# Head-pair scores of the first layer as one product each over stacked rows, a merged prologue, and finer attend steps

## The chip, the cores and the metric

The kernel runs on 1 core of one Trainium2 chip. The metric is the device time of one execution in microseconds (us), the median of several runs. TensorE is called PE here, VectorE DVE, ScalarE ACT, GpSimd POOL and SyncE SP. SP computes nothing in this kernel; it issues DMAs.

## What is computed

Two cross-attention layers run one after the other over x, which has 4 batches of 1024 rows and 320 features. The context has 64 rows of 192 features in each batch.

```python
# layer 0: 20 heads of 16 features, 64 keys
q = heads(x @ Wq); k = heads(ctx @ Wk); v = heads(ctx @ Wv)
out = softmax(q k^T / sqrt(16)) v
x = out @ Wo + bo + x
# layer 1: 8 heads of 40 features, 60 keys; the last 4 context rows give an attention over channels
hs = mha(x @ Wq, enc @ Wk, enc @ Wv)                 # 60 keys
ca_q1 = einsum('btc,th->bch', ca, Wq_ca)[:, indices] # one row for each of 192 channels, repeated to 1024
ca_hs = mha(mha(ca_q1, x, x) @ Wq, ca @ Wk_ca, ca @ Wv_ca)
x = (hs + ca_hs) @ Wout + b_out + x
```

## The kernel before

Features lie on partitions and rows of x on the free axis. A batch is done in two halves of 512 rows, s = 0 and s = 1, so layer 0 has 8 halves, u = 2b + s. Products of fp32 precision are made of two fp32r parts, high (H) and low (L): W·x is WH·xH + WL·xH + WH·xL.

Layer 0, for one half. `project0` makes q in three tiles of 128 features (t = 0, 1, 2; the 64 features of the last tile stand there twice, and its upper 64 rows carry the low part). `maxima0` makes the high-part scores with queries on partitions, and DVE takes each head's maximum from them. `shift0` transposes these maxima into `maxT`, and ACT copies that to `nmaxT0`. `attend0` then makes, for each of the 10 pairs of heads, a tile `sT` of 128 (two heads of 64 keys) x 512 rows. Its key operands `KB0H` and `KB0L` are 128 rows deep with zeros outside the pair's 16-feature heads. The products in `products` (L956), accumulated in one bank, are:

```python
parts = ([(kh, q0H[:, t]), (kh, q0L[:, t]), (kl, q0H[:, t])] if t < 2 else
         [(kh, q0H[:, t]), (kl, q0H[:, t])])
products(R0, b, ("sT", s, p), P, parts + [(ones0[:, p], nmaxT0[:])])
```

ACT takes the exponential of each `sT` tile into `P0` (4 slots). `pv` makes the values of up to four pairs (L1027) and their sums (L1032). `reciprocals0`, `normalize0`, `split_o0` and `output0` end the half. Layer 1 has the same steps with names ending in 1, and after the second half of a batch its attention over channels: `channel_maxima` (24 products, each reduced by DVE), `channel_shift`, `channel_values`, `channel_end`, and the small chain `tokens`, `tokens_back`, `token_scores`, `token_softmax`, `spread`, `final`.

Every engine runs its instructions in one written order. `PRELUDE` lists the steps of batch 0 that come ahead of the loop, and `STEADY` those of one loop turn, in which batch b's second half and channel attention (ahead = 0) are interleaved with batch b+1's layer 0 and first half (ahead = 1). Each engine runs the part of a listed step that is its own and skips steps without one. `ATTEND0` cuts `attend0` into 5 steps. Layer 0 has a ring of three PSUM banks, layer 1 another of three: a product waits (`wait_free`) until the reader of the third product before it is done, and `wait_read` waits for a given tile's reader.

`prologue` is a block of its own, ahead of the layers. It loads all weights, makes the keys, values and token products of all batches in 27 fills (PE into one of four banks, DVE out of it), and stores them in DRAM scratch. SP's last wait is for these stores, and only then do the layers start. Batch by batch, `load0` (POOL's DMAs) and `load1` (SP's DMAs) fetch keys and values back, and POOL spreads them into block form in `blocks0` and `blocks1` (L597). SP also copies rows of layer 1's q to `GS` (`project1`, L558), three copies of 32 rows each.

## Time and profile before

| what | value |
|---|---|
| median of 3 runs (786.53 to 791.39) | 789.1 us |
| the profiled execution's own time | 788.78 us |
| its span, first to last instruction | 787.1 us |
| PE busy in matmuls | 683.1 us (87%) |
| DVE, ACT, POOL busy | 335.3, 273.0, 109.4 us |
| mean granted TensorE clock | 0.925 of full speed |
| ACT's exponential of one layer-0 tile, 80 of them | 596 ns mean |
| layers' first matmul after the prologue | 59.83 us |

The span is one profiled execution. A busy figure is the union of an engine's instructions. Matmuls overlap each other in the pipeline, so the distance from start to start tells what one costs on PE, and its duration doesn't.

### The profile page before, as it was taken

The page shows a single profiled execution, that of the slowest core. Times are in us where ns is not written, and L with a number is a line of the kernel's source. Part 1 is how long each engine was busy: PE and PEld are TensorE (multiplying, and loading weights), DVE is VectorE, ACT ScalarE, POOL GpSimd, SP SyncE. Part 2 cuts the span into 40 slices and gives each one's busy share as a digit, 9 for nine tenths or more (in the row PEclk, how much of TensorE's full clock was granted, in tenths as well). Part 3 has the DMA queues.
Part 4 walks back from the last instruction along what each step waited for, and adds up shares of the span by engine and source line. Part 5 has one row for each costly group of instructions (what it writes and reads, how often), then busy time and mean ns, then how long its engine had stood idle before and what let it go on. Part 6 is the DMA issues. An engine that isn't in the chain of part 4 may idle for free.

```text
span 787.1 us, 10999 instructions
## 1 busy us (share of the span) xinstructions
PE 683.1 (87%) x4150; PEld 473.3 (60%) x4150; DVE 335.3 (43%) x599; ACT 273.0 (35%) x513; POOL 109.4 (14%) x109
## 2 busy tenths in 40 slices
PE   4917889999999989898989989899989988988795
PEld 4604566677566666566657656575756666665463
DVE  4414055073744343354663344255562444254603
ACT  1031324434315534243333534342334434232061
POOL 7137200013001003032001003040010003000000
PEclk9767889989999999999998999999998999998787
DMA  9471001001000003101000013001000012000001
GB/s 287 147 218 57 1 1 51 1 19 51 1 1 1 1 1 117 41 20 51 1 1 1 1 34 116 9 27 44 1 1 1 1 50 67 1 11 0 1 1 67
DMA packets 21293, 29.56 MB, mean 38 GB/s; under 512 B 10467, under 2 KB 13219, under 8 KB 21248
## 3 DMA queue, kind: packets, MB, share of 16 engines
q1 hardware_dynamic: 18736, 20.45, 8.5%
q0 software_dynamic: 2512, 8.44, 3.1%
q8 instruction: 37, 0.61, 0.3%
q14 instruction: 8, 0.07, 0.0%
HBM read 17.52 MB, written 9.76 MB: 35 GB/s over the span
## 4 chain that ended last, share of the span: by engine, by line
issue 48%; PE 25%; POOL 8%; DVE 8%; ACT 2%; POOLq 0%; DMA 0%; DVEq 0%; ACTq 0%; SPq 0%
PE bank L956 19%; POOL XL L623 2%; PE bank L1177 2%; DVE cmax L892 1%; POOL XH L626 1%; DVE o L812 1%; POOL CAS_sb L597 1%; POOL KB0L_sb L597 1%; POOL KB0H_sb L597 1%; DVE nmax L849 1%; ACT q0H L669 1%; DVE PO L868 1%; DVE nmax L783 1%; PE bank L1027 1%; PE bank L1130 1%
## 5 line engine op out<-in xcount | busy, mean ns | idle before, releaser
L662 ACT ACTIVATE P<-bank 128x512 f32<-128x512 f32 x80 | 45.7, 596 | 102.2 <-PE bank L1032 71.5
L734 ACT ACTIVATE PO<-bank 128x384 f32<-128x384 f32 x128 | 54.5, 497 | 46.5 <-PE bank L956 46.1
L892 DVE TENSOR_REDUCE cmax<-bank 128x1 f32<-128x512 f32 x96 | 59.5, 677 | 24.4 <-PE bank L956 24.4
L1177 PE MATMUL bank<-PO,X1N_sb 128*64 128x192 f32 x512 | 57.6, 365 | 0.0
L783 DVE TENSOR_REDUCE nmax<-bank 128x8 f32<-128x512 f32 x64 | 40.2, 681 | 23.6 <-PE bank L956 23.5
L956 PE MATMUL bank<-nmaxT,ones_sb 128*128 128x512 f32 x112 | 45.9, 410 | 0.0
L1177 PEld LDWEIGHTS bank<-PO,X1N_sb 128*64 128x64 f32 x512 | 35.9, 149 | 16.3 <-issue 9.6
L956 PE MATMUL bank<-GS_sb,CAS_sb 96*128 96x512 f32 x96 | 37.7, 464 | 5.2 <-DVE cmax L892 4.2
L623 POOL TENSOR_TENSOR XL<-X_sb,XH 128x1024 fp32r<-128x1024 f32 x8 | 18.8, 2353 | 163.9 <-ACT XH L639 163.7
L956 PE MATMUL bank<-XH,Wq0H 128*128 128x512 f32 x72 | 26.7, 427 | 17.1 <-ACT XH L639 17.1
L956 PE MATMUL bank<-CAS_sb,GS_sb 97*128 97x384 f32 x128 | 38.8, 404 | 3.0 <-DMA CAS_sb<-cmaxT 2.3
L829 DVE SCALAR_TENSOR_TENSOR X_sb<-bank,bo_sb,X_sb 128x512 f32<-128x512 f32 x24 | 18.0, 749 | 53.3 <-PE bank L956 53.2
L956 PE MATMUL bank<-PO,V_sb 128*128 128x512 f32 x80 | 37.2, 606 | 3.8 <-ACT PO L705 2.1
L956 PE MATMUL bank<-q0H,Wo0H 128*128 128x512 f32 x72 | 29.1, 462 | 11.2 <-ACT q0H L669 11.2
L956 PE MATMUL bank<-q0H,KB0H_sb 128*128 128x512 f32 x80 | 34.2, 427 | 3.6 <-issue 2.8
L841 DVE TENSOR_TENSOR q1L<-bank,q1H 128x512 fp32r<-128x512 f32 x24 | 16.6, 692 | 46.1 <-ACT q1H L688 46.1
L855 DVE RECIPROCAL rec<-bank 128x128 f32<-128x128 f32 x8 | 7.7, 957 | 63.9 <-PE bank L1130 63.9
L956 PE MATMUL bank<-q0H,KB0L_sb 128*128 128x512 f32 x80 | 33.6, 420 | 0.0
L597 POOL TENSOR_TENSOR KB1H_sb<-KT,mKB_sb 128x256 fp32r<-128x256 f32 (+1 forms) x12 | 6.5, 543 | 193.4 <-DMA VW_sb<-scratch_VW 192.7
L956 PEld LDWEIGHTS bank<-CAS_sb,GS_sb 97*128 97x128 f32 x128 | 23.7, 206 | 15.9 <-issue 6.6
L705 ACT ACTIVATE PO<-bank 128x512 f32<-128x512 f32 x32 | 19.2, 599 | 36.4 <-PE bank L956 36.4
L646 ACT CAST q0H<-bank 128x512 fp32r<-128x512 f32 x24 | 14.1, 586 | 49.9 <-PE bank L956 49.9
(174 smaller groups left out, 1351.5 us busy)
## 6 DMA issues: line engine op xcount, KB each, us to landing
X_sb<-in_xT POOLq DMA_DIRECT2D x8, 768.0 KB, 4.9
out_T<-x1T SPq DMA_DIRECT2D x8, 512.0 KB, 2.9
scratch_V<-pV SPq DMA_DIRECT2D x1, 1280.0 KB, 7.6
V_sb<-scratch_V SPq DMA_DIRECT2D x4, 320.0 KB, 3.1
GS_sb<-q1H SPq DMA_DIRECT2D x16, 64.0 KB, 2.0
out_T<-x1T SPq DMA_DIRECT2D x8, 128.0 KB, 2.8
KT<-scratch_KT POOLq DMA_DIRECT2D x4, 192.0 KB, 2.6
KT<-scratch_KT SPq DMA_DIRECT2D x4, 192.0 KB, 2.6
```

What stands on the lines that cost most here:

```text
L597: nc.gpsimd.tensor_tensor(dst, x, y, ALU.mult).then_inc(ready, 1)
L623: nc.gpsimd.tensor_tensor(XL[:], X[:, 0:2, half(s)], XH[:, 0:2].bitcast(F32), ALU.subtract)\
L646: nc.scalar.copy(q0H[:, t], R0.bank("q", s, t)[:]).then_inc(q0_hi, 1)
L662: R0.read(nc.scalar.activation(P0[:, i % SLOTS], R0.bank("sT", s, i)[:], ACT.Exp, scale=SCALE0), "sT", s, i)
L705: R1.read(nc.scalar.activation(P1[:, p], R1.bank("sT", s, p)[:], ACT.Exp, scale=SCALE1), "sT", s, p)
L734: R1.read(nc.scalar.activation(PCA[:, n % CSLOTS], R1.bank("csT", p, kt)[:, 0:PC], ACT.Exp, scale=SCALE1), "csT", p, kt)
L783: R0.read(nc.vector.tensor_reduce(nmax0[:, qt, 8 * t:8 * t + 8], R0.bank("max", s, qt, t)[:].rearrange("p (h k) -> p h k", k=NK), axis=AX. ...
L829: R0.read(nc.vector.scalar_tensor_tensor(x, R0.bank("wo", s, t)[:], bo0[:, t:t + 1], x, ALU.add, ALU.add), "wo", s, t)
L841: R1.read(nc.vector.tensor_tensor(q1L[:, t], R1.bank("q", s, t)[:], q1H[:, t].bitcast(F32), ALU.subtract), "q", s, t)
L892: R1.read(nc.vector.tensor_reduce(cmax2[:, m, s:s + 1], R1.bank("cmax", m, s)[:], axis=AX.X, op=ALU.max), "cmax", m, s)
L956: last = nc.tensor.matmul(ring.bank(*name)[0:rows, 0:cols], lhsT, rhs, start=(i == 0), stop=(i == len(parts) - 1))
L1177: last = nc.tensor.matmul(sums1[64 * i:64 * i + 64, 0:C], X1N[:, kt, head:head + 64], PCA[:, n % CSLOTS, C * i:C * i + C], start=(kt == 0) ...
```

## The change

Layer 0's scores of a pair of heads become one product. The pair's 32 features of q are stacked in `QS0`: rows 0 to 31 the high part, 32 to 63 the low part, 64 to 95 the high part again, and rows 96 to 115 the negated maxima of the 20 heads. `KS0` is stacked to match: high keys, high keys, low keys, and the former `ones0` rows. The stack is laid out by SP's DMAs inside SBUF: for each pair three copies of 32 rows x 512, 30 in a half, and one copy that repeats the maxima for pairs 1 to 9 (20 rows x 9 x 512). `attend0` waits for all 30 copies before its first product, and for the repeated maxima before its second. `shift0` uses a product with the identity in place of a transpose and writes its result at partitions 96 to 115. `KB0L`, `nmaxT0` and `ones0` are gone. `load0` moves from POOL's queue to SP's, and fetches the stacked keys in 9 DMAs, beside the two of before. For batch 0 it first waits until the keys have been stored in scratch.

`prologue` is gone as a block. All its loads are issued by SP in one list (`LOADS`), and its fills become steps of `START`, which replaces `PRELUDE`: the keys of layer 0 and the query weights come first, and most context work stands between the first half's attend steps. The stores of layer 1's context follow in `store_context`; `context_done` waits for them. `load1` of batch 0 now comes after the second half's `project0`. `ATTEND0` has 7 steps in place of 5. In `STEADY` they are spread between the same steps of layer 1, and `tokens`, `tokens_back` and `token_scores` come after `shift0` of the second half, where they came before it.

```diff
-ATTEND0 = ([("sT", 0), ("sT", 1), ("sT", 2), ("sT", 3)], [("sT", 4), ("sT", 5), ("pv", 0)],
-           [("sT", 6), ("sT", 7)], [("sT", 8), ("sT", 9), ("pv", 1)], [("pv", 2)])
+ATTEND0 = ([("sT", 0), ("sT", 1), ("sT", 2)], [("sT", 3), ("sT", 4)], [("pv", 0), ("sT", 5)], [("sT", 6), ("sT", 7)],
+           [("sT", 8), ("pv", 1)], [("sT", 9)], [("pv", 2)])
+
+
+SEG = [slice(0, 32), slice(32, 64), slice(64, 96)]
...
+START = [("clear",), ("load_first",), ("keys", 0), ("store_keys",), ("split_query",), ("split0", 0, 0), ("load0", 0),
+         ("blocks0", 0), ("project0", 0, 0, 0), ("project0", 0, 0, 1), ("project0", 0, 0, 2), ("values0_of", 0),
+         ("tables", 0), ("split_weights", 0, "Wo0"), ("maxima0", 0, 0, 0), ("split0", 0, 1), ("keys", 1),
+         ("maxima0", 0, 0, 1), ("context_keys",), ("maxima0", 0, 0, 2), ("maxima0", 0, 0, 3), ("shift0", 0, 0),
+         ("tokens_split",), ("context_queries",), ("attend0", 0, 0, 0), ("context_values", 0), ("attend0", 0, 0, 1),
+         ("values0_of", 1), ("attend0", 0, 0, 2), ("context_values", 1), ("attend0", 0, 0, 3), ("values0_of", 2),
+         ("context_values", 2), ("attend0", 0, 0, 4), ("values0_of", 3), ("attend0", 0, 0, 5), ("context_values", 3),
+         ("store_context",), ("split_weights", 1, "W1"), ("attend0", 0, 0, 6), ("split_weights", 2, "W2"),
+         ("tables", 1), ("reciprocals0", 0, 0), ("normalize0", 0, 0), ("split_o0", 0, 0), ("output0", 0, 0, 0),
+         ("output0", 0, 0, 1), ("output0", 0, 0, 2), ("project0", 0, 1, 0), ("project0", 0, 1, 1),
+         ("project0", 0, 1, 2), ("context_done",), ("load1", 0), ("blocks1", 0), ("split1", 0, 0), ("maxima0", 0, 1, 0),
+         ("handover", 0, 0), ("project1", 0, 0, 0), ("maxima0", 0, 1, 1), ("project1", 0, 0, 1), ("maxima0", 0, 1, 2),
+         ("project1", 0, 0, 2), ("maxima0", 0, 1, 3), ("naturals", 0, 0, 0), ("naturals", 0, 0, 1), ("shift0", 0, 1),
+         ("naturals", 0, 0, 2), ("naturals", 0, 0, 3), ("maxima1", 0, 0, 0), ("maxima1", 0, 0, 1), ("maxima1", 0, 0, 2),
+         ("maxima1", 0, 0, 3), ("attend0", 0, 1, 0), ("shift1", 0, 0), ("attend0", 0, 1, 1), ("scores1", 0, 0, 0),
+         ("attend0", 0, 1, 2), ("scores1", 0, 0, 1), ("attend0", 0, 1, 3), ("scores1", 0, 0, 2), ("scores1", 0, 0, 3),
+         ("attend0", 0, 1, 4), ("values1", 0, 0), ("reciprocals1", 0, 0), ("attend0", 0, 1, 5), ("attend0", 0, 1, 6),
+         ("reciprocals0", 0, 1), ("normalize0", 0, 1), ("split_o0", 0, 1), ("normalize1", 0, 0), ("split_o1", 0, 0),
+         ("output0", 0, 1, 0), ("output0", 0, 1, 1), ("output0", 0, 1, 2), ("split1", 0, 1), ("output1", 0, 0, 0),
+         ("output1", 0, 0, 1), ("output1", 0, 0, 2)]
...
           ("split_o1", 0, 1), ("channel_maxima", 0, 3), ("attend0", 1, 0, 0), ("output1", 0, 1, 0),
-          ("output1", 0, 1, 1), ("output1", 0, 1, 2), ("channel_maxima", 0, 4), ("attend0", 1, 0, 1),
+          ("attend0", 1, 0, 1), ("channel_maxima", 0, 4), ("attend0", 1, 0, 2), ("output1", 0, 1, 1),
+          ("channel_maxima", 0, 5), ("attend0", 1, 0, 3), ("output1", 0, 1, 2), ("channel_maxima", 0, 6),
+          ("channel_maxima", 0, 7), ("attend0", 1, 0, 4), ("channel_maxima", 0, 8), ("channel_maxima", 0, 9),
+          ("attend0", 1, 0, 5), ("channel_maxima", 0, 10), ("channel_maxima", 0, 11), ("split0", 1, 1),
...
+          ("maxima0", 1, 1, 0), ("channel_values", 0, 8), ("channel_values", 0, 9), ("maxima0", 1, 1, 1),
+          ("channel_values", 0, 10), ("channel_values", 0, 11), ("maxima0", 1, 1, 2), ("maxima0", 1, 1, 3),
+          ("channel_end", 0), ("shift0", 1, 1), ("tokens", 0), ("attend0", 1, 1, 0), ("tokens_back", 0),
+          ("attend0", 1, 1, 1), ("token_scores", 0), ("attend0", 1, 1, 2), ("token_softmax", 0), ("attend0", 1, 1, 3),
+          ("spread", 0), ("final", 0, 0), ("attend0", 1, 1, 4), ("final", 0, 1), ("project1", 1, 0, 0),
+          ("attend0", 1, 1, 5), ("project1", 1, 0, 1), ("handover", 1, 0), ("load1", 1), ("attend0", 1, 1, 6),
+          ("project1", 1, 0, 2), ("reciprocals0", 1, 1), ("naturals", 1, 0, 0), ("naturals", 1, 0, 1),
...
 CMAX_PARTS = 12
+KEY_FILLS = 3
+FILLS = 15 + 3 * B
+
+
+
+LOADS = (("keys", ("ctxD", "Wk0")), ("x0", ("X",)), ("query", ("Wq0",)), ("first", ("mKB0", "Wv0", "mV0", "ident", "bo0")),
+         ("attend", ("ones0", "OH0", "E0", "Wo0")), ("x1", ("X",)), ("context", ("Wk1", "m8", "Wkca", "Wvca")),
+         ("values", ("Wq1T", "Wv1", "mV1", "W2", "tok")),
+         ("second", ("W1", "ones1", "mKB1", "mCAS", "OH1", "E1", "bo1", "EX")))
 CONSTS = ("bo0", "bo1", "ident", "OH0", "OH1", "E0", "E1", "mKB0", "mKB1", "mCAS")
-
...
+            def load_first():
+                for group, names in LOADS:
+                    for k in names:
+                        if k == "X":
+                            s = int(group[1])
+                            sp.dma_start(X[:, :, half(s)], a["xT"][:, :, half(s)]).then_inc(here[group], 16)
+                            continue
+                        if k in ("ones0", "ones1"):
+                            sp.wait_ge(cleared, 2)
+                        dst = home[k][SHIFT] if k == "ones0" else home[k][0:H1] if k == "ones1" else home[k][:]
+                        sp.dma_start(dst, a[k]).then_inc(here[group], 16)
+
...
+            def store_keys():
+                sp.wait_ge(fill_read, KEY_FILLS)
+                for b in range(B):
+                    for part in range(2):
+                        sp.dma_start(scr["KT"][b, 0, :, part], kT[0][part][:, :, b].bitcast(F32))\
+                            .then_inc(keys_stored, 16)
+
+            def load0(b):
+                if isinstance(b, int) and b == 0:
+                    sp.wait_ge(keys_stored, 2 * B * 16)
+                else:
+                    R0.wait_before(sp, b, 0)
+                    sp.dma_start(KT0[:], keys_of(b, 0)[:, 0]).then_inc(pack0_here, 16)
+                    sp.dma_start(V0[:], scratch("V0", b)).then_inc(pack0_here, 16)
+                for seg, part in zip(SEG, (0, 0, 1)):
+                    k = keys_of(b, 0)[:, part].rearrange("(j i) t k -> i t j k", j=GROUP)
+                    for t in range(3):
+                        n = len(pairs_of(t))
+                        sp.dma_start(KTS[seg, GROUP * t:GROUP * t + n], k[:, t, 0:n]).then_inc(pack0_here, 16)
+
+            def project0(b, s, t):
+
+                R0.wait_read(sp, b, "q", s, t)
+                for j, p in enumerate(pairs_of(t)):
+                    r = slice(32 * j, 32 * j + 32)
+                    lo = q0L[r, t] if t < 2 else q0H[64 + 32 * j:96 + 32 * j, t]
+                    for seg, x in zip(SEG, (q0H[r, t], lo, q0H[r, t])):
+                        sp.dma_start(QS0[seg, p].bitcast(F32), x.bitcast(F32)).then_inc(stack_here, 16)
+
+            def shift0(b, s):
+                R0.wait_read(sp, b, "maxT", s)
+                sp.dma_start(QS0[SHIFT, 1:PAIRS0].bitcast(F32),
+                             QS0[SHIFT, 0].bitcast(F32).unsqueeze(1).to_broadcast([H0, PAIRS0 - 1, HALF]))\
+                    .then_inc(shift_here, 16)
+
...
+            def store_context():
+                sp.wait_ge(fill_read, 2 * KEY_FILLS + 1)
+                for part in range(2):
+                    for b in range(B):
+                        sp.dma_start(scr["KT"][b, 1, :, part], kT[1][part][:, :, b].bitcast(F32))\
+                            .then_inc(stored, 16)
+                sp.wait_ge(tok_ready, 2)
+                sp.dma_start(scr["TOK"].rearrange("b p c -> p b c"), tok[:].bitcast(F32)).then_inc(stored, 16)
+                sp.wait_ge(fill_read, FILLS)
+                sp.dma_start(scr["V0"][1:B].rearrange("b p f -> p b f"), eV0[:, 1:B]).then_inc(stored, 16)
+                sp.dma_start(scr["VW"].rearrange("b p f -> p b f"), eVW[:].bitcast(F32)).then_inc(stored, 16)
+                sp.dma_start(scr["V1"].rearrange("b p i f -> p b (i f)"), eV1[:].rearrange("p b i f -> p b (i f)"))\
+                    .then_inc(stored, 16)
+                for b in range(B):
+                    sp.dma_start(scr["A3"][b], eA3[:, :, b]).then_inc(stored, 16)
+
...
-                pool.wait_ge(pack0_here, b * 32 + 32)
                 tiles0 = (slice(0, 8), slice(8, 16), slice(16, H0))
-                build(blocks0_ready, b, key_blocks(KB0H, KT0[:, 0], mKB0, tiles0)
-                      + key_blocks(KB0L, KT0[:, 1], mKB0, tiles0))
+                if isinstance(b, int) and b == 0:
+                    pool.wait_ge(fill_read, KEY_FILLS)
+                    pool.wait_ge(here["first"], here_all["first"])
+                    pool.wait_ge(cleared_values, 1)
+                    for i, seg in enumerate(SEG):
+                        nc.gpsimd.tensor_copy(mKS[seg], mKB0[seg, 2 * i:2 * i + 2]).then_inc(mask_ready, 1)
+                        pool.wait_ge(mask_ready, i + 1)
+                    hi = kT[0][0][:, :, 0].bitcast(F32)
+                else:
+                    hi = KT0
+                    pool.wait_ge(pack0_here, b * 16 * 11 + 9 * 16)
+                for i, (dst, x, y) in enumerate(key_blocks(KB0H, hi, mKB0, tiles0)):
+                    nc.gpsimd.tensor_tensor(dst, x, y, ALU.mult).then_inc(blocks0_ready, 1)
+                    pool.wait_ge(blocks0_ready, b * 4 + (i + 1))
+                if isinstance(b, int) and b == 0:
+                    pool.wait_ge(pack0_here, 9 * 16)
+                nc.gpsimd.tensor_tensor(KS0[0:96].rearrange("r p (h k) -> r p h k", h=2),
+                                        KTS[:].unsqueeze(2).to_broadcast([96, PAIRS0, 2, NK]),
+                                        mKS[:].unsqueeze(1).unsqueeze(3).to_broadcast([96, PAIRS0, 2, NK]), ALU.mult)\
+                    .then_inc(blocks0_ready, 1)
+                pool.wait_ge(blocks0_ready, b * 4 + 4)
 
...
                 R0.wait_full(act, b, "maxT", s)
-                R0.read(nc.scalar.copy(nmaxT0[0:H0], R0.bank("maxT", s)[0:H0]), "maxT", s)
+                R0.read(nc.scalar.copy(QS0[SHIFT, 0], R0.bank("maxT", s)[SHIFT]), "maxT", s)
 
             def attend0(b, s, part):
...
-                    last = nc.tensor.transpose(R0.bank("maxT", s)[0:H0, P * qt:P * qt + P], nmax0[:, qt], ident[:])
+                    last = nc.tensor.matmul(R0.bank("maxT", s)[SHIFT, P * qt:P * qt + P], nmax0[:, qt], ident[:],
+                                            start=True, stop=True)
                 R0.filled(last, "maxT", s)
 
...
                     R0.wait_read(pe, b, "maxT", s)
+                    pe.wait_ge(stack_here, (u * 3 * PAIRS0 + 3 * PAIRS0) * 16)
+                    pe.wait_ge(blocks0_ready, b * 4 + 4)
+                    if isinstance(b, int) and b + s == 0:
+                        pe.wait_ge(here["attend"], here_all["attend"])
+                        pe.wait_ge(tables_ready, 1)
+                        pe.wait_ge(fill_read, KEY_FILLS + 1)
 
                 def scores(p):
-                    t = p // GROUP
-                    kh = KB0H[:, 2 * p:2 * p + 2].rearrange("p h k -> p (h k)")
-                    kl = KB0L[:, 2 * p:2 * p + 2].rearrange("p h k -> p (h k)")
-
-                    parts = ([(kh, q0H[:, t]), (kh, q0L[:, t]), (kl, q0H[:, t])] if t < 2 else
-                             [(kh, q0H[:, t]), (kl, q0H[:, t])])
-                    products(R0, b, ("sT", s, p), P, parts + [(ones0[:, p], nmaxT0[:])])
+                    if p == 1:
+                        pe.wait_ge(shift_here, u * 16 + 16)
+                    products(R0, b, ("sT", s, p), P, [(KS0[:, p], QS0[:, p])])
 
                 def values(t):
 
```

## Rows read from the trace of the kernel before

**Rows 1.** A window of 3.5 us: busy by engine (count), then PEclk, DMA share, GB/s.

```profile
460.00:463.50 3.50, 3.50 (x9) 2.71 (x9) 1.20 (x6) 0.74 (x2) 0.00 (x0) 0.51 0.00 0
```

**Rows 2.** Timeline of PE at two attend steps of batch 2: start us, duration us.

```profile
385.08 0.40 PE L956 MATMUL bank<-q0H,KB0H_sb 128*128 128x512 f32 x1
385.32 0.39 PE L956 MATMUL bank<-q0L,KB0H_sb 128*128 128x512 f32 x1
...
459.80 0.54 PE L956 MATMUL bank<-q0H,KB0H_sb 128*128 128x512 f32 x1 [0.71 <-issue]
460.13 0.63 PE L956 MATMUL bank<-q0L,KB0H_sb 128*128 128x512 f32 x1
460.56 0.63 PE L956 MATMUL bank<-q0H,KB0L_sb 128*128 128x512 f32 x1
```

**Rows 3.** Timeline of SP's queue: start us, time to issue.

```profile
8.80 19.12 SPq L262 DMA_DIRECT2D pro_ones<-in_ones  x2
27.97 10.82 SPq L268 DMA_DIRECT2D scratch_KT<-kT0H  x4
38.83 3.79 SPq L268 DMA_DIRECT2D scratch_KT<-kT0L  x4
...
125.99 0.63 SPq L558 DMA_DIRECT2D GS_sb<-q1H  x1
126.67 0.59 SPq L558 DMA_DIRECT2D GS_sb<-q1L  x1
```

**Rows 4.** DMA issues: count, KB each, median us to landing.

```profile
out_T<-x1T SPq DMA_DIRECT2D x8, 512.0 KB, 2.9
...
GS_sb<-q1H SPq DMA_DIRECT2D x16, 64.0 KB, 2.0
...
pro_EX<-in_EX SPq DMA_DIRECT2D x1, 388.0 KB
```

**Rows 5.** A window of the prologue, columns as in the first group.

```profile
32.00:36.00 4.00, 4.00 (x16) 2.65 (x15) 2.69 (x9) 0.00 (x0) 0.00 (x0) 1.00 0.06 27
```

**Rows 6.** Timeline of PE in the prologue's fills.

```profile
35.03 2.32 PE L331 MATMUL pbank<-pro_Wv,pro_ctxD 96*128 96x320 f32 x8
...
38.80 1.51 PE L331 MATMUL pbank<-pro_Wv,pro_ctxD 96*128 96x320 f32 x5
```

**Rows 7.** Timeline of batch 0, first half: first attend product, end of attend.

```profile
79.68 0.76 PE L956 MATMUL bank<-q0H,KB0H_sb 128*128 128x512 f32 x1 [0.71 <-issue]
```

```profile
98.63 0.96 DVE L798 RECIPROCAL rec<-bank 128x128 f32<-128x128 f32 x1 [20.73 <-PE bank L1032]
```

**Rows 8.** Timeline around the second half: DVE's first q read, PE's first maxima1.

```profile
116.40 1.29 DVE L774 TENSOR_TENSOR q0L<-bank,q0H 128x512 fp32r<-128x512 f32 x2
```

```profile
129.37 1.20 PE L1095 MATMUL bank<-KB1H_sb,q1H 128*128 128x192 f32 x9
```

**Rows 9.** Timeline of POOL, batch 0's blocks1.

```profile
77.28 1.78 POOL L597 TENSOR_TENSOR KB1H_sb<-KT,mKB_sb 128x256 fp32r<-128x256 f32 x3
...
81.00 2.75 POOL L597 TENSOR_TENSOR CAS_sb<-TOK_sb,mCAS_sb 96x1536 fp32r<-96x1536 f32 x1
```

**Rows 10.** Timeline of DVE, first reads of q, batch 2, both halves.

```profile
359.88 0.69 DVE L774 TENSOR_TENSOR q0L<-bank,q0H 128x512 fp32r<-128x512 f32 x1 [1.59 <-ACT q0H L646]
...
434.38 0.69 DVE L774 TENSOR_TENSOR q0L<-bank,q0H 128x512 fp32r<-128x512 f32 x1 [1.79 <-ACT q0H L646]
```

**Rows 11.** Timeline of ACT, the copy of the maxima, batch 2, first half.

```profile
382.23 0.58 ACT L650 CAST nmaxT<-bank 20x512 fp32r<-20x512 f32 x1 [1.52 <-PE bank L1000]
```

**Rows 12.** Timeline of DVE in the attend steps of batch 2, first half.

```profile
399.85 3.68 DVE L892 TENSOR_REDUCE cmax<-bank 128x1 f32<-128x512 f32 x6 [2.67 <-PE bank L956]
404.40 2.48 DVE L892 TENSOR_REDUCE cmax<-bank 128x1 f32<-128x512 f32 x4 [0.88 <-PE bank L956]
409.38 2.48 DVE L892 TENSOR_REDUCE cmax<-bank 128x1 f32<-128x512 f32 x4 [2.49 <-PE bank L956]
...
412.12 0.96 DVE L798 RECIPROCAL rec<-bank 128x128 f32<-128x128 f32 x1
```

470 lines of the change are left out of this document (243 added, 227 removed), and 20 rows, old and new, of tables (PRELUDE, STEADY).

## Prediction

> **What bounds the kernel now.** I read the page's busy shares first. PE is busy for 87% of the span, DVE for 43%, ACT for 35%, so outside the prologue the order of PE's instructions sets the time. The reader should then see at what price PE works. There are stretches at half clock: in one of 3.5 us in an attend step the granted clock is 0.51, which is 1.2 GHz [rows 1]. Start to start, a product of 512 columns costs 0.24 us at full clock and 0.43 us at half [rows 2]. A matmul's printed duration (0.40 or 0.63 us) includes its way through the array and is no price. The prologue is a different regime: the first layer matmul comes at 59.83 us, and until then queues and stores set the pace.
>
> **Products removed.** Pairs 0 to 7 lose three of four products, pairs 8 and 9 two of three: 8 x 3 + 2 x 2 = 28 in a half, 224 in all. At 0.24 us that is 6.7 us a half and 54 us in all. This is the most the edit can give. What it pays depends on what is late next.
>
> **What SP now does.** Each half it issues 30 copies of 32 rows, one after the other. The nearest rows are the copies of 32 rows to GS: 0.59 and 0.63 us each, starts 0.68 apart [rows 3], with 2.0 us to landing [rows 4]. I take 0.64 us for each, so 19.2 us of issuing and 21.2 us to the last landing. The copy that repeats the maxima moves 360 KB; the nearest row is 512 KB in 2.9 us, the other end the 2.0 us of 64 KB [rows 4]. I take 2.9 us, as its size is nearer.
>
> **START, to the first attend product.** The old prologue loads as many bytes. Its SP queue stood at one issue from 8.80 to 27.92 us, then at the first key stores, and had issued eight of them at 42.62 us [rows 3]. What it stood behind is EX: 388 KB [rows 4], for which nothing else is left in flight between 32 and 36 us, a DMA share of 0.06 (1 of 16 engines) at 27 GB/s [rows 5]. That makes 14.7 us for EX.
>
> The Trainium skill, "DMA: Bandwidth & Descriptors" (the section on why a DMA increments its semaphore by 16), says that a copy is spread over the largest number of engines up to 16 that divides its row count; 97 rows then go to one. The share of 0.06 agrees. It speaks against the change once more: the repeated maxima have 20 rows, so 10 engines, not 16. At 27 GB/s an engine would move its 18 rows of 2 KB in 1.4 us in place of 0.9, which would add some 0.5 us to each half's wait, 4 us to the sum.
>
> In the new list EX is the last load and SP's key stores for layer 0 come right behind it, on the same queue; everything of `load0`, `project0` and `shift0` queues behind these stores. So: stores issued at 43, landed at 45, nine stacked loads at some 0.5 us each to 49.5, thirty copies to 68.7, landed 70.7, repeated maxima 72.2 us. Before, the first product stands at 79.68 [rows 7]. That gains 7.5 us. Between there and the reciprocal at 98.63 [rows 7] now stand the context fills, 38.80 - 35.03 = 3.77 us for one batch [rows 6], three batches whole and one without its 0.9 us of values: +14.2. The 28 products go, 8 of them at half clock (the new wait is 40 us without work for PE, so that price stays for what comes first): -8.2, and +3.2 for the low clock on the fills and for exponentials now not covered. Sum of the first half: -7.5 + 14.2 - 8.2 + 3.2 = **+1.7, taken as +2**.
>
> **START, the second half.** DVE ends its first read of q at 117.1 (116.40 plus half of the two), and PE reaches maxima1 at 129.37 [rows 8], 12.3 us later. `load1` for batch 0 is now behind the 30 copies in SP's order. From the same q read: 19.2 us of copies, at most 3.2 for its five issues, 2.9 to landing, then POOL's blocks 1.78 + 1.78 + 2.75 = 6.3 [rows 9], 31.6 us. PE waits in order for these blocks, and `attend0` of the half stands behind them: **+19.3**. Bounds: 14 if an issue costs 0.47, 22 if it costs 0.7. The products of this half give 6.7, less 1.0 for the last value step right behind the last exponential (0.6 us and the way there) and 2.5 for half clock after the stall: **-3**.
>
> **A loop turn, first half (3 of them).** The q read ends at 360.6 [rows 10], so the stack is there at 381.8, while the first product stands at 385.08 [rows 2]: hidden, with 3.3 us to spare. The maxima are copied by 382.81 [rows 11] and their repeats land 0.1 + 2.9 later, at 385.8; the second product could start at 385.3. I take 1.0 us of wait (0 to 2.5). The other limit is DVE: from 399.85 to the reciprocal at 412.12 it is busy with channel maxima, 0.62 us each, idle for only 0.88 + 2.49 us [rows 12]. With attend products gone from between, eight reductions stand back to back around one product, and PE waits for their banks, 0.9 us. So 6.7 - 1.0 - 0.9 = 4.8 a half, **-14.4**.
>
> **A loop turn, second half (3).** The q read ends at 435.1 [rows 10], the stack lands at 456.3. The first product stood at 459.80 [rows 2], but `tokens_back` and `token_scores`, which stood ahead of it, now come after, so the spare time is about gone. Between `shift0` and the second product there is only the small `tokens` step, so most of the 3.0 us of the repeat copy is open, and the token chain (PE, DVE, ACT in turn) has less attend work between its links: -6.7 + 2.6 = -4.1 a half (bounds -6.7 and -1), **-12.3**.
>
> **Clock.** PE's work is thinner in every attend step, with waits of 1 to 3 us in it. The nearest row is the half clock at 460 us, after small token products [rows 1]. I add 0.8 us for each loop half: **+5** (0 to 20).
>
> Moved at no cost: POOL's key blocks (three multiplies and one larger for six), covered as POOL is busy for 14% of the span; the DMAs of `load0` on SP, 11 issues of at most 0.64 us = 7 us, at a turn's start, tens of us ahead of the q copies; weight splits on ACT and POOL in the first half, covered by the fills. Uncovered, these would cost their own length, 3 to 7 us once.
>
> **Sum** against the profiled execution's 788.8 (the median is 789.1, the same to 0.3): 788.8 + 2 + 19.3 - 3 - 14.4 - 12.3 + 5 = 785.4, so **785 us**. Nearly all of the 54 us would be given back in START, on waits for SP's copies, and on the clock. A measurement of this kernel can tell about 1% from no change.
>
> **Rivals.** (A) START is short: the key stores don't queue behind EX. Then the first half starts 13 us earlier and all else stays: 772. For it: EX is another DMA, and some stores might pass on the other engines; against it: in the old trace that is where SP stood.
> (B) The seven finer steps cover all waits, and all products pay in full: 785 - 22 = 763. For it: PE had hardly an idle time of its own in these stretches. Against it: the repeat copy has no cover in the second halves.
> (C) Slower: SP can't keep the pace of 0.64 us. The place is the wait for the stack at `attend0`, in every half. It decides from (385.1 - 360.6 - 2.0) / 30 = 0.75 us for an issue on; at 0.8 the stack is 1.6 us late in first halves and 5 in second ones, 20 us over three turns, and START pays 4.8 twice: 815. Only half of that if PE is late for other reasons: 801. For it: 30 in a row have not been seen, only 3. Against: those three were even.
> (D) The clock falls to half for most of each attend stretch: +15 in place of +5 and more after the stalls: 800.
> (E) Issuing is cheap and overlaps, the stack lands some 6 us after the q read even in START: 13 us less in each of its halves, 759. Rows 3 speak against it. The Trainium skill, same page, on issuing engines, says that the time on the sequencer "is usually small relative to the DMA itself"; here the rows give 0.6 of 2.0 us, and thirty in a line are ten times the landing.
> That the change doesn't do what it says could only show as more than 10 products a half, which the text of the kernel excludes.
>
> **How the numbers follow.** Forecast 785 (777 to 793) 0.42; A 0.15; B 0.12; C 0.15; D 0.13; E 0.03. Faster by over 1% means below 780.9: A, B, E and a quarter of the forecast's own range, 0.40. Slower means above 796.7: C and two thirds of D, 0.23. The range 763 to 805 leaves out E, half of B and most of C, under 0.2.
>
> **What would show it.** Right: SP's copies 0.64 us apart; the first attend product near 71 and the second near 72 us; PE idle for about 19 us before maxima1 in START, released by POOL's blocks; in turns, PE idle for 1 to 3 us before the second attend product, released by the repeat copy; a loop turn some 9 us shorter than before. Wrong: key stores landed before 35 us (A); copies more than 0.75 us apart, or PE waiting for the stack in turns (C); a mean clock below 0.88 (D). I'm least sure of START's two terms and of the clock.

## The result and the profile after

The changed kernel takes 859.9 us (858.3 to 861.33, 4 runs) and the kernel before, on the same chip, 789.6 us. The ratio is 1.089, interval 1.085 to 1.094. I had forecast 785 with a range of 763 to 805: the time is outside it, and on the other side. The profiled execution has a span of 856.7 us (before 787.1) and a mean granted clock of 0.853 (before 0.925). One run below, no_repeat, has its profile from a slow execution, 19.5 us over the fastest of its four, so its row in the table is too high by up to that.

First the page of after: PE's busy row, and the slices of PE and of its clock.

```profile
PE 677.9 (79%) x3958; PEld 456.8 (53%) x3958; DVE 347.0 (40%) x606; ACT 270.6 (32%) x512; POOL 92.1 (11%) x78
...
PE   4803883988889977887899967898799967898885
PEclk8855987889988978699989978699988968699777
```

224 products are gone, at 0.24 us 54 us of work, and PE's busy time fell by only 5.2 (from 683.1). (The count fell by 192, from 4150: `shift0` now has 8 small products a half where it had 4.) Its idle time rose by 74.8, which gives the 69.6 of the span. Where the other 49 us went can be read from the clock: PE stood at half clock for 252 us, before for 119. Not all of that time costs work, since PE was idle in part of it: it was busy in 170 of the 252 us, and in 87 of the 119. That is 83 us more of work at half clock, 41 us lost. The work took longer at the lower clock by most of what the change removed.

The waits of PE in after: releaser, us in total, times, longest.

```profile
PE bank L1102 <- DMA QS<-q0H: 30.9, 1, 30.9
PE bank L1245 <- POOL CAS_sb L550: 27.4, 4, 13.9
PE bank L1102 <- DMA QS<-QS: 26.6, 7, 4.6
```

None of the three was in the kernel before to this extent. The third is the repeat copy, the second the key blocks of layer 1, the first START's stack. In START, on SP's queue and on PE (the counterparts of [rows 3] and [rows 7]):

```profile
21.98 0.29 SPq L432 DMA_DIRECT2D loaded_EX<-in_EX  x1
22.32 11.03 SPq L438 DMA_DIRECT2D scratch_KT<-early_kT0H  x1
...
49.31 4.14 SPq L452 DMA_DIRECT2D KTS<-scratch_KT  x9
53.50 0.64 SPq L461 DMA_DIRECT2D QS<-q0H  x1
54.18 0.59 SPq L461 DMA_DIRECT2D QS<-q0L  x1
...
72.88 0.95 SPq L465 DMA_DIRECT2D QS<-QS  x1
```

```profile
74.48 0.77 PE L1102 MATMUL bank<-QS,KS_sb 128*128 128x512 f32 x1 [30.94 <-DMA QS<-q0H]
79.04 1.22 PE L1102 MATMUL bank<-QS,KS_sb 128*128 128x512 f32 x2 [3.80 <-DMA QS<-QS]
...
151.65 2.79 PE L1245 MATMUL bank<-KB1H_sb,q1H 128*128 128x192 f32 x12 [13.87 <-POOL CAS_sb L550]
```

The copies start 0.64 us apart to the end. PE's stack wait is 30.9 us long. The second half's maxima1 starts at 151.65, before at 129.37 [rows 8].

Batch 2's first half in the loop, PE (the counterpart of [rows 2]), and four windows. A window has its stretch and length, then the busy time and count of PE, PE's weight loads, DVE, ACT and POOL, then the granted clock, the DMA share and GB/s:

```profile
425.46 0.47 PE L1102 MATMUL bank<-QS,KS_sb 128*128 128x512 f32 x1
429.00 1.22 PE L1102 MATMUL bank<-QS,KS_sb 128*128 128x512 f32 x2 [3.06 <-DMA QS<-QS]
430.01 1.48 PE L1102 MATMUL bank<-q1H,W2H 128*128 128x512 f32 x3
431.29 1.48 PE L1102 MATMUL bank<-q1H,W2L 128*128 128x512 f32 x3
```

```profile
429.00:434.50 5.50, 5.50 (x13) 4.33 (x14) 1.02 (x3) 1.09 (x2) 0.00 (x0) 0.50 0.00 0
499.30:509.50 10.20, 8.54 (x62) 6.26 (x62) 0.45 (x2) 2.45 (x7) 0.00 (x0) 0.50 0.07 13
339.50:365.00 25.50, 19.00 (x81) 15.19 (x81) 9.18 (x15) 5.05 (x10) 5.87 (x7) 0.67 0.13 40
...
425.50:429.00 3.50, 0.44 (x2) 0.12 (x2) 2.82 (x6) 2.26 (x4) 0.00 (x0) 0.81 0.46 89
```

The reader should see the order of events: an idle stretch of 3.06 us, then every product 0.43 us from the next, (431.29 - 430.01) / 3, for 5.5 us. The wait itself is paid once more in the clock behind it. The second window lies behind the same wait in the batch's second half, 4.6 us long. The third window is the next place: layer 1's stretch at a turn's start, at a clock of 0.67.

Why is it slow there? PE waits for the key blocks, POOL for `load1`, and SP's `load1` for the last `final` of the batch before (`R1.wait_before`; SP's own order also puts it behind `final`'s stores). SP and POOL after:

```profile
333.20 0.39 SPq L491 DMA_DIRECT2D KT<-scratch_KT  x1
```

```profile
338.48 1.79 POOL L550 TENSOR_TENSOR KB1H_sb<-KT,mKB_sb 128x256 fp32r<-128x256 f32 x3 [75.29 <-DMA VW_sb<-scratch_VW]
```

```profile
345.01 2.82 PE L1245 MATMUL bank<-KB1H_sb,q1H 128*128 128x192 f32 x12 [4.52 <-POOL CAS_sb L550]
```

And before:

```profile
301.47 0.39 SPq L546 DMA_DIRECT2D KT<-scratch_KT  x1
```

```profile
306.69 1.79 POOL L597 TENSOR_TENSOR KB1H_sb<-KT,mKB_sb 128x256 fp32r<-128x256 f32 x3 [63.35 <-DMA VW_sb<-scratch_VW]
```

The token chain now comes behind `shift0` and the attend steps, `final` with it, so the load is issued 6.3 us ahead of the turn's end (the reciprocal at 339.5) where it was issued 10.3 ahead of it (311.8).

The table has the stretches between the starts of DVE's reciprocals of layer 0, which end the halves, and PE's sums over the profiled span. All numbers are us of the profiled executions, which can lie some us from the median of their kernel (ex_split's is 841.1 with a median of 849.7), so a difference of a few us between two rows is not certain.

| kernel | START, 1st half | 2nd half | three turns | the rest | PE idle | at half clock |
|---|---|---|---|---|---|---|
| before | 98.6 | 57.2 | 503.5 | 127.8 | 104 | 119 |
| after | 102.9 | 72.5 | 546.2 | 135.1 | 179 | 252 |
| no_repeat | 111.5 | 81.0 | 550.2 | 134.3 | 146 | 269 |
| busy_wait | 102.7 | 74.2 | 534.9 | 136.2 | 156 | 211 |
| load1_early | 104.2 | 65.0 | 543.6 | 135.1 | 170 | 241 |
| tokens_back_early | 103.3 | 72.4 | 522.8 | 128.2 | 174 | 197 |
| act_three | 99.5 | 72.6 | 525.6 | 135.7 | 166 | 221 |
| ex_split | 94.5 | 72.4 | 538.0 | 134.5 | 167 | 221 |
| three_mended | 88.9 | 63.9 | 507.8 | 128.9 | 138 | 157 |
| one_product_before | 92.2 | 52.3 | 487.8 | 133.0 | 110 | 163 |
| order_of_before | 88.4 | 59.2 | 506.6 | 133.2 | 128 | 163 |
| unstacked_new_lists | 75.2 | 62.1 | 519.1 | 135.6 | 103 | 126 |
| merged_products_of_before | 73.2 | 62.4 | 509.4 | 128.1 | 92 | 81 |
| merged_own_x1 | 73.3 | 61.7 | 506.6 | 128.0 | 87 | 95 |

### The profile page after: what moved, and what is told of

Its sections match the earlier page's. It is cut to its first block, busy times and chain, and to the rows that moved or that the text cites. A ratio compares the mean times of both kernels' runs of the same rounds, so it can differ in the third digit from the quotient of the medians.

```text
span 856.7 us, 10965 instructions
## 1 busy us (share of the span) xinstructions
PE 677.9 (79%) x3958; PEld 456.8 (53%) x3958; DVE 347.0 (40%) x606; ACT 270.6 (32%) x512; POOL 92.1 (11%) x78
## 3 DMA queue, kind: packets, MB, share of 16 engines
q1 hardware_dynamic: 39136, 43.03, 19.5%
## 4 chain that ended last, share of the span: by engine, by line
issue 39%; PE 33%; DVE 9%; POOL 7%; SPq 6%; DMA 4%; ACT 3%; POOLq 0%; DVEq 0%; ACTq 0%
PE bank L1102 23%; SPq L461 3%; DMA QS<-QS 3%; PE bank L1049 2%; DVE nmax L875 2%; DVE cmax L984 2%; POOL XL L596 2%; PE bank L1327 2%; SPq L438 2%; PE bank L1175 1%; POOL CAS_sb L550 1%; PE bank L1180 1%; POOL XH L599 1%; PE bank L1245 1%; POOL KB1H_sb L550 1%
## 5 line engine op out<-in xcount | busy, mean ns | idle before, releaser
L1102 PE MATMUL bank<-QS,KS_sb 128*128 128x512 f32 x80 | 40.9, 569 | 57.9 <-DMA QS<-q0H 30.9
L1102 PEld LDWEIGHTS bank<-QS,KS_sb 128*128 128x128 f32 x80 | 18.2, 245 | 68.1 <-issue 34.5
L1245 PE MATMUL bank<-KB1H_sb,q1H 128*128 128x192 f32 (+1 forms) x96 | 18.1, 349 | 27.4 <-POOL CAS_sb L550 27.4
L1102 PE MATMUL bank<-q0H,Wo0H 128*128 128x512 f32 x72 | 31.3, 494 | 7.8 <-ACT q0H L672 5.0
L941 DVE TENSOR_REDUCE nmax<-bank 128x8 f32<-128x480 f32 x32 | 19.9, 654 | 40.8 <-PE bank L1245 40.8
L1180 PEld LDWEIGHTS bank<-P,OH_sb 128*32 128x32 f32 x640 | 22.3, 129 | 20.0 <-issue 19.4
L1245 PEld LDWEIGHTS bank<-KB1H_sb,q1H 128*128 128x128 f32 x96 | 17.0, 262 | 29.3 <-issue 14.3
```

The source lines that it names most:

```text
L941: R1.read(nc.vector.tensor_reduce(nmax1[:, qt], R1.bank("max", s, qt)[:].rearrange("p (h k) -> p h k", k=NK)[:, :, 0:K1], axis=AX.X, op=AL ...
L1102: last = nc.tensor.matmul(ring.bank(*name)[0:rows, 0:cols], lhsT, rhs, start=(i == 0), stop=(i == len(parts) - 1))
L1180: last = nc.tensor.matmul(sums0[32 * c:32 * c + 32, 0:P], OH0[:, p], P0[:, p % SLOTS, P * c:P * c + P], start=(p == 0), stop=(p == PAIRS0 ...
L1245: last = nc.tensor.matmul(R1.bank("max", s, qt)[:, 192 * t:192 * t + n], q1H[:, t, P * qt:P * qt + P], KB1H[:, first:first + HEADS1[t]].re ...
```

## The experiments

The kernel before took 787.8 to 788.7 us beside them, and 789.6 beside the kernel after. So a difference between two times below can be off by 1 to 2 us; the ratios are free of that. Each edit is made in the kernel after, if nothing else is said.

**no_repeat.** Takes the repeat copy away; the shift by the maxima becomes a product of its own, over rows 96 to 115 alone.

```diff
-products(R0, b, ("sT", s, p), P, [(KS0[:, p], QS0[:, p])])
+products(R0, b, ("sT", s, p), P, [(KS0[0:96, p], QS0[0:96, p]), (KS0[SHIFT, p], QS0[SHIFT, 0])])
```

> The changed kernel, with the maxima added by a product of their own (20 rows deep, same operands for every pair) in place of the DMA that repeats them: 20 products a half in place of 10, no wait for the repeat. Theory 1 (the change is slow by its new waits, and each wait is followed by half clock): the seven or eight waits of 3 to 5 us go, 26.6 us by the trace, the half clock that follows them gives some 10 back, ten more products a half cost 8 x 10 x 0.24 = 19: 860 falls to about 842. Theory 2 (PE's work is too thin for full clock whatever it waits for): the added products are as good as free, and the wait's 27 us go: 833. Theory 3 (the 30 copies themselves slow the other engines): the copies stay, the gain is the wait less the products, 852.

Measured: 859.1 to 878.6 us, median 874.4. All theories missed. The waits did go (PE idle -33), but even the fastest run is level with after's 859.9. PE at one attend step at a granted clock of 1.00, and its window:

```profile
441.85 2.61 PE L1096 MATMUL bank<-QS,KS_sb 96*128 96x512 f32 x6
```

```profile
441.80:444.40 2.60, 2.60 (x8) 1.11 (x7) 1.92 (x4) 2.12 (x4) 0.00 (x0) 1.00 0.00 0
```

Six products take 2.54 us to the next (444.39), 0.42 each, where a product of the kernel before takes 0.24 [rows 2]. Products of 96 rows, from row 0 on, here alternate with products of 20 rows, from row 96 on. A change of depth alone doesn't do it: in the kernel before a product 96 deep (384.50, two of them) is followed by one 128 deep (385.08), and over 22 such neighbours of 512 columns at full clock the median from start to start is 0.24 us. So it is the 20-row product, and whether by its size or by its place no run here tells.

```profile
384.50 0.74 PE L956 MATMUL bank<-GS_sb,CAS_sb 96*128 96x512 f32 x2
```

A pair costs 0.85 us, where before's four products cost 0.96: nearly all of the saving is gone. For the repeat copy by itself act_three is the test.

**busy_wait.** Fills the wait for the repeated maxima with 12 thrown-away products.

```diff
                     if p == 1:
+                        R0.wait_free(pe, b, "sT", s, 1)
+                        for _ in range(12):
+                            nc.tensor.matmul(R0.bank("sT", s, 1)[:], KS0[:, 0], QS0[:, 0], start=True, stop=True)
                         pe.wait_ge(shift_here, u * 16 + 16)
```

> The changed kernel, with twelve products thrown away in the wait for the repeated maxima (2.8 us at full clock, in the next tile's bank, overwritten after). The wait itself stays as long. If the half clock after a wait is a cost of its own (theory 1), keeping PE at work removes a good part of it: up to 3.4 us in each of 8 halves, 860 falls to 840 to 850. If only the wait's length costs, nothing changes or it gets 0 to 10 us slower: 860 to 870.

Measured: 848.9 us, ratio 1.075 (1.070 to 1.080), 11 us under after. The same place as above:

```profile
424.06 2.96 PE L1167 MATMUL bank<-QS,KS_sb 128*128 128x512 f32 x12
427.24 0.73 PE L1102 MATMUL bank<-QS,KS_sb 128*128 128x512 f32 x2 [0.21 <-DMA QS<-QS]
427.81 0.86 PE L1102 MATMUL bank<-q1H,W2H 128*128 128x512 f32 x3
428.51 0.86 PE L1102 MATMUL bank<-q1H,W2L 128*128 128x512 f32 x3
```

PE works 96 products more and is done sooner. Behind the wait the products are 0.23 us apart, in place of 0.43. So the half clock is a cost of the idle time, and it is shown apart from the wait. The Trainium skill, "TensorE: Matmul & The Clock Gate" (HAM oscillation), says that short runs of products between waits for DMAs bring the engine back to the low clock at each wait. The trace of after agrees: a stretch at half clock follows each of the six waits of 3.0 to 4.6 us for the repeated maxima in the turns.

**load1_early.** `("context_done",), ("load1", 0)` stand ahead of `("project0", 0, 1, 0)`, so that SP issues these loads before the 30 copies.

> The changed kernel, with batch 0's layer-1 loads issued by SP ahead of the second half's 30 copies in START, instead of behind them. Both theories of the stall before maxima1: it is 13.9 us in the trace. If only its length counts, 860 falls by 14 to 846. If the half clock that follows it (17 us of it at 141 us) counts too, by up to 20 to 840. If the context stores hold SP up there anyway, since the loads must wait for them, the gain is 5 or less.

Measured: 852.0 us, ratio 1.081 (1.077 to 1.085). The second half is 7.5 us shorter, half of its +15.3. In place of the idle 13.9 us PE now waits 5.0 us for the repeated maxima of this half, which the longer wait had covered (QS<-QS, 31.5 us in 8 waits, was 26.6 in 7). None of the three forecasts has 8 us: 14 or 20 were expected, or 5 and less.

**tokens_back_early.** In `STEADY` the token steps and `final` stand where before had them, ahead of most attend steps.

```diff
-("channel_end", 0), ("shift0", 1, 1), ("tokens", 0), ("attend0", 1, 1, 0), ("tokens_back", 0), ...
+("channel_end", 0), ("tokens", 0), ("tokens_back", 0), ("maxima0", 1, 1, 2),
+("maxima0", 1, 1, 3), ("token_scores", 0), ("shift0", 1, 1), ("token_softmax", 0), ("attend0", 1, 1, 0), ("spread", 0), ...
```

> The changed kernel, with the token chain and final of a loop turn back in front of shift0 and the first attend steps, as before the change. load1 of the next batch waits for final, so it starts some 8 us earlier. The stall of 4.4 us before maxima1 in each turn (3 turns) goes, -13; if the half clock of 17 us that follows each stall goes with it, -24 more: 823 to 847. Rival: the wait for the repeated maxima in the second half, no longer covered by tokens, grows by 1 us a turn and the stack of copies comes late, and the sum stays within 1% of 860.

Measured: 828.7 us, ratio 1.052 (1.047 to 1.057). This one list is worth 31 us, 44% of the loss. Its waits:

```profile
PE bank L1102 <- DMA QS<-QS: 26.5, 7, 4.6
PE bank L1245 <- POOL CAS_sb L550: 16.0, 4, 13.7
```

The repeat wait is unchanged; the wait for the blocks is 11.4 us less, all of it in the turns. The time at half clock falls by 54 us, all of it time in which PE was at work, which is worth 27 us. So most of the gain is clock (PE is busy 25.6 us less and idle 4.4 less): in after a wait of 4.5 us stands in a stretch of 25.5 us with a clock of 0.67 (the window at 339.50 above). The same stretch here, with a wait of 0.7 us:

```profile
337.60:363.10 25.50, 20.72 (x126) 14.62 (x125) 9.48 (x15) 7.49 (x15) 2.49 (x2) 0.93 0.12 37
```

The edit moves the token products as well as the wait, so what of the 31 us is the wait's own is argued from this stretch. Without the stack the same late lists cost less (unstacked_new_lists below).

**act_three.** ACT writes the maxima of three pairs, the DMA the other seven, and PE waits ahead of pair 3.

```diff
-R0.read(nc.scalar.copy(QS0[SHIFT, 0], R0.bank("maxT", s)[SHIFT]), "maxT", s)
+R0.read(nc.scalar.copy(QS0[SHIFT, 0:3], R0.bank("maxT", s)[SHIFT].unsqueeze(1)
+                       .to_broadcast([H0, 3, HALF])), "maxT", s)
```

> The kernel after, with ScalarE writing the maxima of a half to the first three pairs in its one copy, and the transfer repeating them to the other seven only; TensorE waits for it ahead of pair 3. Theory (the repeat copy, issue to landing about 5 us, leaves TensorE idle 26.6 us in seven halves, and the half clock behind each idle stretch costs again): these waits shrink to under 5 us in sum, ScalarE's copy grows by about 1 us a half, and the time falls by 10 to 25 us, to 835 to 850. Rival (the missing pace is set by ScalarE's exponentials, which a longer copy delays, or the wait moves to pair 3): within 5 us of 860.

Measured: 838.2 us, ratio 1.065 (1.062 to 1.069), 21.6 us less. PE's wait for QS<-QS fell from 26.6 to 8.5 us. ACT's copy, 579 ns before this edit:

```profile
L653 ACT CAST QS<-bank 20x1536 fp32r<-20x1536 f32 x8 | 11.4, 1431 | 23.1 <-PE bank L1146 23.1
```

**ex_split.** EX is loaded as 96 rows and 1 row.

```diff
-sp.dma_start(dst, a[k]).then_inc(here[group], 16)
+sp.dma_start(dst[0:96], a[k][0:96]).then_inc(here[group], 16)
+sp.dma_start(dst[96:CH], a[k][96:CH]).then_inc(here[group], 16)
```

> The kernel after, with the selector table EX (97 rows of 4 KB) loaded as 96 rows and 1 row, so that its descriptors may spread over the queues' engines. Theory (EX sits ahead of the first key stores and makes the first of them take 11.0 us; what follows, the 30 copies and the 9 loads of stacked keys, is a chain in SP's order): the first key store lands about 7 us sooner and the first attend product starts 5 to 10 us sooner than 74.5; the time falls by 5 to 10 us, to 850 to 855. Rival (the chain is set by the copies' own pace of 0.64 us and the query rows): the first attend product stays within 2 us of 74.5, and the time within 4 us of 860.

Measured: 849.7 us, ratio 1.080 (1.077 to 1.084). SP and PE:

```profile
24.68 0.29 SPq L434 DMA_DIRECT2D loaded_EX<-in_EX  x1
25.02 1.30 SPq L442 DMA_DIRECT2D scratch_KT<-early_kT0H  x1
...
39.11 4.14 SPq L456 DMA_DIRECT2D KTS<-scratch_KT  x9
```

```profile
65.00 0.77 PE L1106 MATMUL bank<-QS,KS_sb 128*128 128x512 f32 x1 [19.11 <-DMA QS<-q0H]
```

The first store takes 1.30 us to issue in place of 11.03, and the whole chain behind it comes 9.5 us earlier. EX's 97 rows did block the stores.

**three_mended.** The four edits above that mend something, together (load1_early, tokens_back_early, act_three, ex_split).

> The kernel after with four edits together: the token steps and final back ahead of the attend steps, load1 of batch 0 ahead of the query projection of its second half, EX loaded in two parts, and ScalarE writing the maxima of three pairs. The one product a pair of heads stays. Theory (each mended by itself gave 31 and 8 us, and the repeat wait with its clock is worth 10 to 25): 795 to 815, so at best level with the kernel before, since the 30 copies a half and the idle time they cause stay. Rival A (the one product is itself a gain of 20 us or more that only these waits hid): 770 to 785. Rival B (the gains overlap): 820 to 830.

Measured: 794.9 us, ratio 1.010 (1.007 to 1.014). As low as the theory went: the kernel is where it began, with 28 products a half fewer.

**one_product_before.** In the kernel before, `parts + [(ones0[:, p], nmaxT0[:])]` becomes `parts[0:1]`.

> The kernel BEFORE, with only the first of the three or four products of each pair in the scores of the first layer; the low parts and the shift by the maxima are left out, 28 products a half fewer, nothing added. It bounds from above what fewer score products are worth without the copies. Theory (28 products at 0.23 us are 6.6 us a half, but ScalarE's and VectorE's work sets the pace of the attend stretch to within 1 to 2 us): 4 to 5 us a half, 750 to 757. Rival (the stretch is bound by exponentials, or TensorE's clock falls when it has less to do): over 775.

Measured: 764.5 us, ratio 0.968 (0.963 to 0.973): 23 us less, 2.9 a half where the price of 28 products gives 6.7. That lies between theory and rival. The forecast for the halves alone had been 4.8 and 4.1. The same stretch in this kernel and in before, right behind a half's end:

```profile
294.30:312.00 17.70, 14.32 (x71) 11.53 (x72) 8.46 (x14) 4.00 (x9) 3.61 (x3) 0.71 0.18 56
```

```profile
311.80:330.00 18.20, 15.12 (x84) 11.92 (x83) 8.59 (x14) 5.29 (x12) 2.18 (x2) 0.91 0.17 54
```

PE was at half clock for 163 us in place of 119, and at work in 41 of the 44 us more: 20 us lost. Waits that hardly existed before have grown, without any copy or moved step. PE now comes to the key blocks of layer 1 before they are there:

```profile
PE bank L956 <- ACT P L662: 7.4, 9, 1.6
PE bank L1095 <- POOL CAS_sb L597: 5.6, 3, 1.9
```

In the kernel before, the wait for the blocks is 1.3 us in three and that for the exponentials (`P`) 2.1 us in two. PE's idle time is 110 us in all, where it was 104. Of the 44 us, 24 stand at the three turns' starts, around this wait of 1.8 to 1.9 us (0.4 to 0.6 in before), and 17 in the 32 us ahead of each turn's end, where PE is idle only 0.6 to 0.8 us more. So in part the clock falls behind a wait, as in after; that PE's thinner work does the rest is argued, as no run thins PE without moving its waits.

**order_of_before.** Stacked product and merged prologue with before's five attend steps and before's step lists; load1 early, EX in two parts, ACT writes the maxima of four pairs.

> The stacked single product and the merged prologue of the kernel after, but with the step lists of before: five coarse attend steps in place of seven, the steps around them in before's order in the loop and in the second half of batch 0; load1 of batch 0 ahead of the second query projection; EX loaded in two parts; ScalarE writes the maxima of the first four pairs, so that a first attend step of four pairs waits for no transfer. Theory (the stacked product is worth its 3 to 4 us a half once nothing waits for the copies, and the finer steps were a loss: with four mended edits the loop turns still took 178.3 us against 173.6 before, with a 5.6 us gap between the third and fourth score product): loop turns of 168 to 172 us and 770 to 780 in all, faster than both kernels. Rival A (the finer steps cost nothing, the copies themselves are what costs): 790 to 800. Rival B (a coarse first step needs the repeated rows as late as the fine one did, so only the turn with the gap changes): 782 to 790.

Measured: 792.9 us, ratio 1.005 (1.002 to 1.008). Rival A: the finer steps cost nothing that can be told (three_mended had 794.9, and the intervals overlap). That it is the stack that costs is shown by merged_products_of_before below.

**order_start_filled.** The same with 40 thrown-away products in START's stack wait.

> The kernel of the run beside this one (step lists of before, stacked product) with 40 thrown-away 128x512 products in TensorE's wait of about 20 us for the query copies of the first half, into the bank of the score that comes next. Theory (an idle stretch costs again in half clock behind it): the granted clock is 1.0 or nearly so in the first attend stretch, which gets 2 to 5 us shorter; the same off the whole. Rival (the attend stretch is paced by ScalarE's exponentials and VectorE, or the 40 products outlast the wait): within 2 us of the other run, or up to 3 us slower.

Measured: 789.1 us, ratio 1.001 (0.999 to 1.004), 3.8 us less, with intervals that overlap. The profiled execution has a first half of 92.5 in place of 88.4, as its stack landed 4 us later. From the first attend product on, the stretch takes 24.4 us in both, at a clock of 0.92 and 0.91, so the gain that was expected there didn't come. The 40 products took 9.4 of the 22 us; 12.8 stayed idle ahead of the attend products. Inconclusive: too few to test it.

**unstacked_new_lists.** The kernel after without the stack: no copies, no `KTS`, no repeat copy; the products of before, with `KB0L` back. Prologue, seven steps and lists stay as in after.

```diff
-products(R0, b, ("sT", s, p), P, [(KS0[:, p], QS0[:, p])])
+parts = ([(kh, q0H[:, t]), (kh, q0L[:, t]), (kl, q0H[:, t])] if t < 2 else
+         [(kh, q0H[:, t]), (kl, q0H[:, t])])
+products(R0, b, ("sT", s, p), P, parts + [(KS0[:, p], QS0[:, 0])])
```

> The kernel after without the stacked rows: the scores of the first layer are again the three or four products of a pair over the unstacked queries and keys, no copy of query rows, no stacked keys, no repeat of the maxima; its merged prologue, its seven attend steps and its step lists stay. Theory (the copies cost START a wait of 31 us and the second halves theirs, the repeat wait 22 us with its clock; the late token steps, 31 us, stay): the first attend product at 44 to 50 in place of 74.5, and 800 to 825. Rival (the stacked product is a gain of 3 us or more a half once its waits are paid): 840 or more.

Measured: 792.4 us, ratio 1.006 (1.003 to 1.009), below the range I gave. Among after's lists the stack costs 67 us net, with the products that it saves counted. The late key blocks stay: PE waits for them 14.4 us in three turns. Yet this kernel is only 20 us behind the next one, which has before's lists, the early `load1` and EX in two parts. So the costs of the late lists and of the stack are no sum; each is larger beside the other.

**merged_products_of_before.** The same edit in order_of_before; the two differ by the stack alone (and ACT's copy for it).

> The merged prologue with the products of before: as the run beside this one, and with before's attend steps and step lists, load1 of batch 0 early and EX in two parts. It differs from order_of_before (792.9) by the stacked product alone. Theory (in START the copies' wait of 19 us goes, against 28 products a half more, 3 to 4 us a half): 765 to 778, faster than both kernels, so that the stacked product is worth less than its copies cost. Rival (the waits in START end on the context's fills and tables instead, and each half pays its 28 products): 790 to 800.

Measured: 772.9 us, ratio 0.980 (0.978 to 0.982), 2% faster than before, and 20 us faster than the stacked kernel with the same lists. From the end of the first half to the end of the span, order_of_before and then this kernel:

```profile
88.40:787.40 699.00, 604.73 (x3678) 406.41 (x3678) 307.21 (x511) 260.30 (x489) 70.35 (x60) 0.91 0.18 50
```

```profile
73.20:773.10 699.90, 622.62 (x3874) 428.78 (x3874) 307.00 (x511) 254.03 (x489) 72.21 (x66) 0.95 0.09 27
```

Seven halves have 196 products fewer, 47 us at full clock, and PE is 18 us less busy and the stretch 1 us shorter. With the stack PE worked 110 us at half clock in this stretch, without it 57: 26 us lost. It was also idle 17 us more. In START the 15.2 us between 88.4 and 73.2 are what the stack's chain costs on top.

**merged_own_x1.** The same with a tile of its own for layer 1's split input, and before's `STEADY` word for word.

```diff
-X1H, X1L = XH, XL
+X1H, X1L = sb("X1H", [P, 3, HALF], F32R), sb("X1L", [P, 2, HALF], F32R)
```

> As merged_products_of_before, with tiles of their own for the split input of the second layer, as before has, and split0 and split1 where before's lists have them. Theory (the shared tile holds split0 of the next batch back and costs a wait of about 2 us a loop turn): 3 to 8 us below merged_products_of_before. Rival (the wait is hidden by what runs beside it): the same within 2 us.

Measured: 769.3 us, ratio 0.974 (0.971 to 0.978), 3.5 us less, as expected. Tile and order of steps changed together, so which of them gives it is open. This beats both kernels: 2.6% under before, 10.5% under after.

## Why the prediction was wrong

By its own steps:

- *What SP now does.* 0.64 us a copy: right, in START and in turns. Rival C had its point at 0.75 and didn't come. The repeated maxima: 2.9 us forecast. In START the copy is issued at 72.88, the ACT copy of batch 2's first half is over at 423.53, and PE goes on at 79.04 and 429.00: 6.2 and 5.5 us with the issue. The last window shown above has 89 GB/s on a DMA share of 0.46, that is 7.4 engines at 12 GB/s each, half the 27 GB/s of EX's engine [rows 5]. The size was off, by a factor of about two. The share stays at 0.6 or less through this copy, as it would with 20 rows on 10 of 16 engines. The Trainium skill, "DMA: Bandwidth & Descriptors" (Anatomy of one DMA), fits a DMA that GpSimd issues as 2.0 us and its bytes at 436 GB/s, an estimate of 2.8 us here; the trace of this copy, which SP issues, has about twice that.
- *START, first half.* +2 forecast, +4.3 measured. The first product at 74.5 (71 forecast), as the stores' issues ended at 47.4 and not 43.
- *START, second half.* +16.3 forecast (19.3 less 3), +15.3 measured. From SP's first copy (120.09) to the end of the blocks (148.65 + 2.75) are 31.3 us; I had 31.6. Right, and load1_early gave half of it back. The expected idle of 19 us is one of 13.9, as PE reached the place later with the rest of its work.
- *The loop turns.* **This is the step that failed.** I had -14.4 and -12.3, with the clock's +5: -21.7 for three turns. Measured: +42.7 (546.2 less 503.5), which is 64 of the 75 us between forecast and time. Three things are in it. First, a wait I had not looked for: I saw that the token chain was moved, and asked only whether it covered the repeat copy, not who waits for its end. `final` releases `load1`, `load1` the key blocks, these PE. Putting it back gave 31 us. Second, the repeat copy, 22 us (act_three). Third, the products were taken at 4.1 to 4.8 us a half, while even in a kernel with no copy and no moved step they gave 2.9 (one_product_before).
- *Clock.* +5 forecast, with 20 as the far end. PE worked 83 us more at half clock, 41 us lost. I named a mean clock below 0.88 as the sign of rival D (800 us, chance 0.13); it was 0.853. D was the right mechanism and had the wrong size, as I gave it only the attend stretches and the stalls in START: each wait in the turns costs again behind itself (busy_wait, tokens_back_early). That thinner work costs clock too is argued only.
- *The rest*, taken as nothing, is +7.3: 127.8 to 135.1. It goes away with the token steps (128.2).

The range failed as its high end came from one mechanism at a time, and the late load was in none. Waits, their clock and the late load came together.

Of the 70 us that after lost, the experiments return 8 (load1), 10 (EX), 22 (repeat) and 31 (tokens) one by one, and 65 together; set against the kernel before of the same session, each is 1 to 2 us less. The merged prologue is a gain that this hid: the first half ends 25 us earlier without the stack (73.2 against 98.6), and 5 of that is lost again in the second half. Left open: what of one_product_before's low clock is thinner work and what waits, how much of the 31 us is the wait for the blocks, and why no_repeat's times vary so much.

## What to carry to other kernels

Price a removed product by what the engine's clock and its next wait do with the room, not by its length at full clock: here 6.7 us a half were worth 2.9 with nothing else changed, and less than nothing with copies to wait for. Of every step that is moved, follow its last result through all queues to whoever waits for it; one list, with a semaphore three engines on, cost 31 us, more than the 23 that the removed products gave by themselves. And operands that must first be laid out by a queue of small transfers need that queue's whole length (30 x 0.64 us) as cover, in the worst half and not in the usual one.
